# Four more warm-up pieces on TensorE between the first steps of an eight-core transformer block

**Profiler page.** One profiled execution on the slowest core, in us unless ns is written; L12 is line 12 of the kernel. 1 busy time (PEld: TensorE's weight loads), 2 busy tenths in 40 slices (PEclk: granted clock), 3 DMA queues, 4 the chain that ended last, 5 costly groups with the idle time before them and its releaser, 6 DMA issues.

```text
span 205.2 us, 3398 instructions; the slowest of 8 cores (201.0 to 205.2 us)
## 1 busy us (share of the span) xinstructions
PE 194.2 (95%) x1320; PEld 160.3 (78%) x1320; DVE 120.9 (59%) x240; ACT 101.1 (49%) x163; POOL 58.7 (29%) x67
## 2 busy tenths in 40 slices
PE   8799999976999999999999999999999989999893
PEld 8789688865889887787799889999987967477262
DVE  0034498898979733966565679487784774000251
ACT  2000412231835446458812977856496484967600
POOL 1034363356534730123330020000000193580300
PEclk9957999999699999999999999999999999999999
DMA  6999999995000000010041000000000000000001
GB/s 150 270 309 332 337 341 343 328 355 200 6 2 0 2 3 0 0 56 0 0 161 46 0 0 3 0 3 0 0 0 5 0 0 0 0 0 3 0 0 51
DMA packets 4769, 16.96 MB, mean 83 GB/s; under 512 B 529, under 2 KB 785, under 8 KB 4370
## 3 DMA queue, kind: packets, MB, share of 16 engines
q1 hardware_dynamic: 4754, 16.75, 24.9%
HBM read 16.49 MB, written 0.26 MB: 82 GB/s over the span
## 4 chain that ended last, share of the span: by engine, by line
PE 79%; DVE 8%; issue 4%; ACT 4%; DMA 3%; POOL 1%; SPq 0%; DVEq 0%; POOLq 0%
PE psum L285 13%; PE psum L287 12%; PE psum L286 12%; PE psum L987 10%; PE psum L1157 4%; PE psum L1045 4%; PE psum L1119 4%; PE psum L1211 3%; DMA pack<-in_packed 3%; PE psum L869 3%; PE psum L881 2%; DVE lnA L647 2%; PE psum L1061 1%; DVE small L620 1%; PE psum L976 1%
## 5 line engine op out<-in xcount | busy, mean ns | idle before, releaser
L987 PE MATMUL psum<-w12r 128*128 128x256 f32 x128 | 33.4, 409 | 1.1 <-DVE c_lo L610 1.1
L987 PEld LDWEIGHTS psum<-w12r 128*128 128x128 f32 x128 | 25.3, 207 | 5.0 <-issue 1.4
L406 POOL TENSOR_TENSOR w12r<-w12r,pack 128x510 f32<-128x510 f32 x16 | 16.7, 1054 | 11.8 <-DMA w12r<-in_fw 11.8
L285 PE MATMUL psum<-e_lo,xn_hi 128*128 128x256 f32 x64 | 18.7, 293 | 0.0
L286 PE MATMUL psum<-e_hi,xn_lo 128*128 128x256 f32 x64 | 18.1, 283 | 0.0
L287 PE MATMUL psum<-e_hi,xn_hi 128*128 128x256 f32 x64 | 18.1, 283 | 0.0
L440 POOL TENSOR_TENSOR part_sum<-part_sum,l_s 128x1024 f32<-128x1024 f32 x6 | 14.3, 2385 | 11.4 <-ACT l_s L577 10.9
L822 DVE RECIPROCAL rec<-psum 128x512 f32<-128x512 f32 x1 | 3.4, 3358 | 22.1 <-PE psum L1191 22.1
L285 PE MATMUL psum<-xTD_lo,se_hi 128*128 128x256 f32 (+1 forms) x44 | 15.5, 352 | 0.0
L412 POOL TENSOR_SCALAR small<-small 128x2 f32<-128x2 f32 x12 | 3.5, 289 | 39.9 <-DVE small L628 39.9
L620 DVE BATCH_NORM_STATS2 small<-xs 128x6 f32<-128x256 f32 x32 | 11.9, 414 | 4.8 <-DMA xs<-in_x 4.6
(11 more groups left out here) (179 smaller groups left out, 486.1 us busy)
## 6 DMA issues: line engine op xcount, KB each, us to landing
w12r<-in_fw SPq DMA_DIRECT2D x16, 512.0 KB, 15.8
xs<-in_x SPq DMA_DIRECT2D x4, 256.0 KB, 13.6
slot_s<-in_slot SPq DMA_DIRECT2D x1, 1024.0 KB, 14.3
se_f<-in_slotT SPq DMA_DIRECT2D x1, 1024.0 KB, 18.0
w_f<-in_w SPq DMA_DIRECT2D x1, 1024.0 KB, 5.4
wo0s<-in_wo SPq DMA_DIRECT2D x1, 640.0 KB, 12.5
wk0s<-in_wk SPq DMA_DIRECT2D x1, 512.0 KB, 4.4
wv0s<-in_wv SPq DMA_DIRECT2D x1, 512.0 KB, 7.8
```

Source lines behind the costliest of these rows:

```text
L285: nc.tensor.matmul(outp, lhs[0], rhs[1], start=start, stop=False, skip_group_check=True)
L406: g_.tensor_tensor(first, first, packs["w0"][:, at:at + 2].unsqueeze(2).to_broadcast([P, 2, D - 1]), ALU.subtract).then_inc(w_sub, 1)
L987: last = mm(bank[5][:, m * D:(m + 1) * D], w12r[g % WBUFS][:, w1c + m * P:w1c + (m + 1) * P], w12r[g % WBUFS][:, w2c:w2c + D], start=c == ...
```

**Old kernel.**

- time, 3 runs: 206.69, 206.7, 207.2 us
- profiled execution: 207.34 us; span of the slowest core, core 5: 205.2 us
- spans of cores 0 to 7: 201.0, 202.5, 201.8, 203.1, 203.8, 205.2, 202.6, 202.4 us
- mean granted TensorE clock, cores 0 to 7: 1.000, 0.998, 1.000, 0.999, 0.982, 0.975, 1.000, 0.992
- busy on core 5: PE 95%, PE's weight loads 78%, DVE 59%, ACT 49%, POOL 29%

**Task.**

```python
x = x + xattn0(layernorm(x), ctx)        # 8 heads of 64; keys and values from ctx (64 rows) + positions
x = x + ffn0(layernorm(x))               # two linear layers with nothing between: W2 @ W1 is formed first
x = x + xattn1(layernorm(x), ctx)        # 16 heads of 16, sigmoid in place of the softmax
x = x + slot_ffn(layernorm(x))           # soft slots: logits, softmax, gelu MLP, mix back

# inside xattn0
k = (ctx + pe) @ Wk;  v = (ctx + pe) @ Wv
sim = (x @ Wq) @ k.T * scale             # formed as x @ (Wq @ k.T)
out = softmax(sim) @ v @ Wo + bo         # formed as probs @ (v @ Wo)
```

**Patch.** The words warm.6, warm.7, warm.8 and warm.9 are put into ORDER: ahead of keys, of fuse.0.0, of heads_k (behind warm.3) and of scores.0. Each is a step of 4 products, as the others. A warm step waits for nothing (only warm.0 waits, for the tile of ones) and signals nothing; it writes bank 7. No other step changes its place. The diff is of the one string; the rest of it is line breaks that have moved.

```diff
-ORDER = """fold.0.0 keys_out warm.0 warm.5 ld_k0 warm.4 rstd.A.0 warm.1 warm.2 keys stats.A.0 values_out values fuse.0.0 ld_pack aggr.A.0
-normed.A.0 fold.0.1 stats.A.1 aggr.A.1 warm.3 heads_k scores_max.0 xT.A.0 fuse.0.1 xT_out.A.0 scores.0 heads_v scores_out.0
...
+ORDER = """fold.0.0 keys_out warm.0 warm.5 ld_k0 warm.4 rstd.A.0 warm.1 warm.2 warm.6 keys stats.A.0 values_out values warm.7 fuse.0.0
+ld_pack aggr.A.0 normed.A.0 fold.0.1 stats.A.1 aggr.A.1 warm.3 warm.8 heads_k scores_max.0 xT.A.0 fuse.0.1 xT_out.A.0 warm.9
+scores.0 heads_v scores_out.0 rstd.A.1 normed.A.1 xT.A.1 fuse.0.2 probsT.0 fold.0.2 scores.1 fold.0.3 softmax_sum.0 rstd.A.2
...
```

More of the change, by code:

```diff
@@ L48 @@
 WBUFS = 3
-ORDER = """fold.0.0 keys_out warm.0 warm.5 ld_k0 warm.4 rstd.A.0 warm.1 warm.2 keys stats.A.0 values_out values fuse.0.0 ld_pack aggr.A.0
-normed.A.0 fold.0.1 stats.A.1 aggr.A.1 warm.3 heads_k scores_max.0 xT.A.0 fuse.0.1 xT_out.A.0 scores.0 heads_v scores_out.0
-rstd.A.1 normed.A.1 xT.A.1 fuse.0.2 probsT.0 fold.0.2 scores.1 fold.0.3 softmax_sum.0 rstd.A.2 fuse.0.3 fold.1.0 softmax_rec.0
-softmax_out.0 ld_v0 attend.0 heads_k_out softmax.0 xT.A.2 xT_out.A.1 l1_keys probsT_out.0 fuse.1.0 ld_w.0.0 stats.A.2 aggr.A.2
@@ L57 @@
[L57 to L80, removed]
@@ L81 @@
-hidden_out.2.0 shift.0 shift.1 res S_out.2 e2.0 hidden.0.1 ld_w.3.3 e2.1 shift.2 hidden.1.1 hidden.2.1 e2.2 shift.3 S_out.3
-e2.3 hidden.3.1 hidden_out.3.0 process.0 shift.4 hidden_out.0.1 part.4 process.1 ld_w.2.3 hidden_out.1.1 hidden_out.2.1
+ORDER = """fold.0.0 keys_out warm.0 warm.5 ld_k0 warm.4 rstd.A.0 warm.1 warm.2 warm.6 keys stats.A.0 values_out values warm.7 fuse.0.0
+ld_pack aggr.A.0 normed.A.0 fold.0.1 stats.A.1 aggr.A.1 warm.3 warm.8 heads_k scores_max.0 xT.A.0 fuse.0.1 xT_out.A.0 warm.9
@@ new lines @@
+scores.0 heads_v scores_out.0 rstd.A.1 normed.A.1 xT.A.1 fuse.0.2 probsT.0 fold.0.2 scores.1 fold.0.3 softmax_sum.0 rstd.A.2
+fuse.0.3 fold.1.0 softmax_rec.0 softmax_out.0 ld_v0 attend.0 heads_k_out softmax.0 xT.A.2 xT_out.A.1 l1_keys probsT_out.0
+fuse.1.0 ld_w.0.0 stats.A.2 aggr.A.2 scores.2 fold.1.2 fuse.1.1 heads_v_out fold.1.1 normed.A.2 rstd.B.0 scores_max.1 bias.0
+csplit.0 ld_x.0 fold.1.3 xT.B.0 xT_out.A.2 rstd.A.3 fold.2.0 fold.2.2 attend_out.0 probsT.1 softmax.1 fold.2.1 fuse.1.2 ld_q0
@@ new lines @@
+fuse.1.3 scores_out.1 stats.B.0 aggr.B.0 rstd.B.1 softmax_sum.1 wqo_lo attend.1 softmax_rec.1 softmax_out.1 ffn.0 normed.B.0
+rstd.C.0 scores_max.2 scores_out.2 probsT.2 softmax.2 xT.A.3 stats.A.3 fuse.2.0 softmax_sum.2 aggr.A.3 scores.3 xT.B.1
+probsT_out.1 attend.2 xT_out.B.0 softmax_rec.2 fuse.2.1 ffn.1 fold.3.2 fold.2.3 normed.A.3 softmax_out.2 fuse.2.2 bias.1
+attend_out.1 csplit.1 stats.B.1 rstd.B.2 aggr.B.1 ffn_out.0 xT.C.0 normed.B.1 wqo fold.3.0 fuse.2.3 xT.B.2 stats.C.0
+scores_max.3 xT_out.A.3 aggr.C.0 probsT_out.2 probsT.3 xT_out.B.1 rstd.C.1 squares.1 l1_values attend.3 attend_out.2
@@ new lines @@
+scores_out.3 softmax.3 query.0 normed.C.0 stats.B.2 aggr.B.2 se_scale fold.3.1 ffn.2 ld_w.0.1 fuse.3.0 softmax_sum.3 ffn_out.1
+sig.0.0 xT.C.1 fuse.3.1 query.1 softmax_rec.3 sig.0.1 fuse.3.2 squares.0 xT.C.2 softmax_out.3 ld_x.1 l1_keys_out normed.B.2
+fuse.3.3 val.0.0 xT_out.C.0 rstd.C.2 ld_b2 probsT_out.3 bias.2 stats.C.1 val.0.1 xT_out.B.2 sig.1.0 csplit.2 aggr.C.1 ld_o0
+se_out.0 ld_w.0.2 l1_values_out attend_out.3 query_out.0 ld_w.0.3 sig_out.0.0 stats.B.3 normed.C.1 ffn_out.2 xT.B.3 stats.C.2
@@ new lines @@
+aggr.C.2 xT_out.C.1 aggr.B.3 proj.0 se_out.1 ld_x.2 ffn.3 sig_out.0.1 query_out.1 rstd.B.3 sig_out.0.3 sig_out.0.2 ld_kv1
+normed.C.2 sig.1.1 query.2 fold.3.3 normed.B.3 val.1.0 val.1.1 bias.3 sig.2.0 se_out.2 csplit.3 val_out.0.1 xT.C.3 ld_w.1.0
+proj_out.0 stats.D.0 sig_out.1.1 xT_out.B.3 proj.1 ld_w.1.2 xT_out.C.2 rstd.C.3 ffn_out.3 ld_x.3 sig.2.1 rstd.D.0 aggr.D.0
+stats.C.3 se_out.3 query.3 aggr.C.3 ld_w.1.1 val.2.0 sig_out.1.0 sig_out.1.2 sig_out.1.3 query_out.2 normed.C.3 val_out.1.1
+sig_out.2.1 proj_out.1 sig_out.2.0 ld_w.1.3 ld_w.2.0 xT_out.C.3 stats.D.1 val.2.1 sig_out.2.3 sig_out.2.2 xT.D.0 normed_out.D.0
@@ new lines @@
+rstd.D.1 normed.D.0 aggr.D.1 query_out.3 val_out.2.1 xT_out.D.0 normed.D.1 sig.3.0 sig_out.3.0 sig_out.3.1 proj.2 proj_out.2
+sig.3.1 stats.D.2 normed_out.D.1 sig_out.3.2 aggr.D.2 sig_out.3.3 rstd.D.2 normed.D.2 val_out.3.1 xT.D.1 xT_out.D.1 proj_out.3
+L_part.0.0 val.3.0 normed_out.D.2 stats.D.3 val.3.1 L_part.1.0 aggr.D.3 proj.3 xT_out.D.2 normed.D.3 xT_out.D.3 xT.D.2 L_out.0
+L_part.0.1 L_out.1 L_part.1.1 L_part.2.1 rstd.D.3 ld_qo scale.0 top.1 fill.0 L_part.1.2 scale.1 L_out.2 xT.D.3 L_part.2.0
@@ new lines @@
+T_out.0 T_out.1 normed_out.D.3 L_part.0.2 scale.2 L_part.0.3 L_part.1.3 top.2 L_part.2.2 L_out.3 L_part.2.3 L_out.4 fill.1
+scale.3 L_out.5 scale.4 L.3 T.0 T.1 top.3 T_out.2 L.4 L.5 T_out.3 T.2 ld_w.2.2 w1.0 S.0 top.4 scale.5 L_out.6 top.5 T_out.4
+part.1 scale.6 part.2 top.6 T.3 S_out.0 L.6 T.4 T_out.5 S.1 part.3 T.5 L.7 T.6 w1.1 ld_w.2.1 L_out.7 scale.7 top.7 S.2 w1.2 T.7
+hidden.0.0 w1.3 S_out.1 hidden.1.0 topT hidden.2.0 ld_w.3.2 T_out.6 T_out.7 hidden.3.0 hidden_out.0.0 topT_out hidden_out.1.0
@@ L83 @@
+spread S.3 hidden_out.2.0 shift.0 shift.1 res S_out.2 e2.0 hidden.0.1 ld_w.3.3 e2.1 shift.2 hidden.1.1 hidden.2.1 e2.2 shift.3
+S_out.3 e2.3 hidden.3.1 hidden_out.3.0 process.0 shift.4 hidden_out.0.1 part.4 process.1 ld_w.2.3 hidden_out.1.1 hidden_out.2.1
 process.2 hidden_out.3.1 e2.4 shift.5 hidden.4.0 ld_slot process.3 e2.5 e2.6 hidden.4.1 hidden.5.0 hidden_out.4.0 hidden.5.1
```

**Effect.** Change in run time: +0.53%.

Over 16 executions of each kernel, the median went from 206.03 to 207.31 us. The ratio of the means over the whole executions is 1.0053, with a 95% interval of 1.0028 to 1.0078: slower by about half a per cent, 1.1 us (207.28 against 206.19).

The account below looks back on a forecast made before the run. TensorE's own queue was taken to bound the stretch; pieces add 3.2 us at full clock, while core 5 pays 2.1 and regains 2.4. The slowest core ends 0.5 us later: 206.7 + 0.5 = 207.2 us, range 205.8 to 208.6.

Parts of the forecast that it names:

- TensorE's queue bounds this stretch: From keys to the first scores, TensorE's steps follow each other with gaps under or about a microsecond, so its queue bounds.
- The fall of the clock costs a core 2.4 us: First weight product to first scores: 9.66 us on core 5 at low clock, 7.29 on core 6 at full clock.
- The change levels the cores: Whole kernel: core 6 goes from 202.6 to 205.8 us, core 5 to 204.9; levelling outweighs shortening of the longest.
- The price of the pieces: Ahead of keys, weight product, heads_k and scores: about 1.0 us each less the gap filled; +3.2 us on core 6.
- What is lost here is not won back: After the first scores: core 5 starts them 2.7 us after core 6 and ends 2.6 us after it.
- strongest way to the other side: Pieces hold every clock and later VectorE waits swallow 1.5 us on full-clock cores: slowest core about 204.3, kernel 205.8 us.
- The slowest core was put at 205.7 us: End of the slowest core: near 205.7 us instead of 205.2, 0.5 us later, giving 206.7 + 0.5 = 207.2 us.
- One core of eight still falling, for 208.5 us: Should one core still fall to the low clock, it pays its pieces on top, for some 208.5 us.

**Why the prediction was right in kind and too high in its terms.**

**What caused the outcome.** The kernel became slower because the four pieces stand in TensorE's own queue and are paid by every core, while what they buy, a clock that doesn't fall early on, was needed by few: a core is called fallen here when its mean clock is under 0.986, and before the change 28 cores of 316 were, at least one in 22 of 34 executions. The slowest core ended at 204.5 us on average over those 34, and at 203.6 us over the twelve of them without a fall: the kept clock is worth 1.0 us to it. With all four pieces no core of 120 fell, and the slowest ended at 205.1 us: the pieces cost it 1.6. The difference, 0.6 us, is what the change costs against these 34; against the sixteen executions of the result, which happened to be shorter, it is 1.1.

Only the piece ahead of keys is needed to hold the clock. Over the three kernels that have it no core of 200 fell. With it alone, no core of 52 did, the cores had a mean span of 202.8 us, and the slowest ended at 203.8 us on average, in two executions only; the other three pieces on top raised the mean span to 204.4 us and the slowest to 205.1, so 1.3 us of the cost is theirs. With the three others and without it five cores of 92 fell.

**TensorE's queue bounds this stretch: right.** On core 6, at full clock before and after, the first scores moved by 2.05 us and the end by 1.6.

**The fall of the clock costs a core 2.4 us: right for a long fall.** With keys delayed and TensorE idle instead, a fallen core took 9.63 us from its first weight product to its first scores, and a core at full clock 7.29. On the core that had set the time, the weight product went from 3.73 to 1.89 us. Where the fall set in later, on core 4 before the change, the same stretch took 8.97 us, 1.7 more than at full clock.

**"The change levels the cores": right.** The spans went from 201.0 to 205.2 us to 204.0 to 205.1 us. The full-clock cores moved up and took over as the slowest, as foretold.

**The price of the pieces was too high.** The prediction put 3.2 us on a core with full clock: about 1.0 for each piece less the gap that it fills, 1.4 for the two early pieces and 1.8 for the two late ones. Measured over many cores, the two early ones together cost 1.0 us (28 cores), the two late ones 1.3 and all four 2.0 (204.4 against 202.4). The late pieces are the term that was too high from the start: on core 6 they put 0.79 and 0.58 us into the chain, where the prediction had 1.0 and 0.8. The duration of a group of matmul rows, 1.05 us, reaches beyond the start of what follows; from the start of the piece to that start it is 0.89. The two early pieces came nearer to their 1.4: the first weight product starts at 11.9 us in the mean on the six traced cores that had full clock before, at 13.2 with all four pieces and at 13.0 with the two early ones, 1.1 to 1.3 later.

The prediction also had the two early pieces at 1.0 and 0.4, and alone each costs 0.4. The weight product waits for GpSimd, 0.43 to 0.78 us on four of the six full-clock cores before, and one delay ahead of it, whether by a piece or by keys that start later, goes into that wait: with keys delayed and no piece added, the cores that kept their clock had a mean span of 202.3 us, no more than before (202.4). The sum of the two pieces took this wait off once, as it should, so this is an error in the split and not in the 3.2 us.

**"What is lost here is not won back" was a little too strict.** From the first scores to the end, the cores took 182.2 to 183.5 us before and 182.5 to 182.8 after: 0.3 us are won back in the mean. The prediction's strongest way to the other side had 1.5 us won back there; its other half, that the pieces hold every core's clock, came true.

**The slowest core was put at 205.7 us, and is at 205.1; that the time fits is luck.** The 0.6 us too much come from the price of the pieces. The time is the slowest core's span plus 2.1 us, so 205.7 would have meant 207.8 us. But the prediction added its 0.5 us to the median of three executions, 206.7, while the span of 205.2 from which it counted belonged to another one, of 207.34 us. The two errors cancel, and 207.2 us lies beside the measured 207.31. The sum was also made for one full-clock core only: core 1 shows no wait ahead of its weight product, and by the same terms it would have ended at about 206.3 us (202.5 + 3.8). It ended at 204.1.

**One core of eight still falling, for 208.5 us: did not happen.** With all four pieces none of 120 cores fell. With the three others and without the one ahead of keys, four of eleven executions had a fall, and they took 209.2 to 209.9 us.

**A rival in the trace, the low clock at 51 us, explains nothing of the difference.** It is there before and after. Of the cores after the change, the three that have it take 182.7 to 182.8 us from their first scores to the end, and the five without it 182.5 to 182.6: it costs 0.2 us. Over all executions after the change the 48 cores with a mean clock of 0.990 to 0.992 have spans 1.0 us longer than the other 72 (205.0 against 204.0), but in the trace the three are the cores that were already last at their first scores (22.05 to 22.41 us against 21.46 to 21.94), so the low clock marks the late cores more than it makes them late.

What was not settled is whether the piece ahead of keys alone beats the kernel before. Its two executions that count, 205.78 and 206.03 us, have a ratio of 0.9945 with an interval that holds 1.

**What to carry to other kernels.**

Filler work on TensorE is worth its time only where the clock would fall without it; put in one piece at a time, and look at every core over many executions, as the slowest of eight is set by the one that fell. Price a piece from its start to the start of what follows, and look one wait further down: a piece ahead of a wait for another engine costs less than it takes (0.4 of 0.89 us here), and pieces in a queue with hardly a wait are paid by all cores (1.3 us for two). A rare fall is a matter of chance per core, so a change that removes it can narrow the spread and yet raise the median.

**What the runs showed of the hardware.**

The instant at which TensorE reaches full rate differs between cores of one execution, and the warm-up work shows it where the clock rows don't. The matmul records of L890 alone (8 of them make a piece), after the change, by microsecond: busy time and count of PE and of its weight loads, granted clock, DMA. First core 7, from 5 to 8 us, then core 4, from 5 to 6:

```profile
5.00:6.00 1.00, 1.00 (x6) 1.00 (x6) 1.00 0.88 189
6.00:7.00 1.00, 1.00 (x7) 1.00 (x6) 1.00 0.97 299
7.00:8.00 1.00, 1.00 (x11) 1.00 (x11) 1.00 1.09 270
...
5.00:6.00 1.00, 1.00 (x11) 1.00 (x10) 1.00 0.71 187
```

The clock reads 1.00 throughout, also where the count is half. The Trainium skill, page "TensorE: Matmul & The Clock Gate", section "Seeing it yourself", warns that such clock records can be unreliable; the counts here bear that out for the first microseconds. The same page, section "What's actually happening", has half rate as the default that activity releases, and says that the point of the rise varies; the 6 to 7 and then 11 to 12 records per microsecond, and the different instants, agree.

In the trace after the change this sets the order of the cores: those whose rate rose later start keys later, from 8.09 us on core 4 to 9.29 on core 7, and the spans, 204.0 to 205.1 us, stand in exactly the order of these starts. It would also explain why the time is so steady, if among eight cores there is nearly always one that rises late; one traced execution can't show that.

The clock fell without a long stop. On core 4 before the change, it was at 0.61 from 12 to 13 us and 0.50 from 13 to 15, and TensorE had waited for nothing ahead of keys and 0.68 us ahead of the weight product. Longer waits go with more falls: of the 40 traced cores without the piece ahead of keys, five waited over 1.0 us there (1.04 to 1.80 us) and four of them fell; of the 35 with shorter waits or none, two did. So a wait there makes a fall likelier, and is neither needed for one nor enough: the fifth waited 1.04 us, in the kernel with a piece ahead of the weight product, and kept a granted clock of 1.00 from 10 to 20 us.
